# The head of each layer in a six-layer local-attention block: the second tile's products among the first's, and rounding on ScalarE in a ternary feed-forward

## The edit

In the ternary feed-forward the rounding of the product row (multiply by the inverse step, add 1.5 * 2^23) goes from DVE to ACT, which does it as an activation with a scale and a new constant as bias, ahead of its copy of the turned row. At the head of a layer:

- PE turns the second item's rows first, and makes the second item's queries between the two halves of the first's values, and the first half of the second's values after it has turned the first's queries; the first `step` no longer makes these two. The first's queries are turned into the second PSUM pair, not the first.
- ACT squares the first item's keys into a buffer of their own (`first_key_sq`, in space of `probs`), straight after the queries, with no wait for the queries' sum; the order of its other work in `start` changes with PE's.
- DVE sums the first keys' squares between the sine and the cosine products, and adds the two rotated parts of the first keys itself; POOL did that before, and still does for all other items. POOL's loop over tiles has its first tile taken out for it.

Left out of the diff are the constant `plus_round`, the counts of the waits on constants, and the starting counts of the semaphores `rounded` and `rotated`, which move with the operations.

```diff
@@ -736,7 +737,6 @@
             def round_h(item):
                 dve.wait_ge(h_ready[item.seq], item.this)
                 largest(1, item, h[item.seq][:])
-                round_row(1, item, h[item.seq][:])
             def add_down(item):
                 seq, tile = item.seq, stream_tile(stream, item)
                 dve.wait_ge(down_ready[seq], item.this)
...
@@ -766,6 +767,12 @@
                 act.activation(xqT[seq][:].rearrange("p c n -> p (c n)"), turned_x[seq], ACT.Identity,
                                bias=minus_round[:]).then_inc(xqT_copied[seq], 1)
 
+            def round_h(item):
+                seq = item.seq
+                act.wait_ge(steps_made[1][seq], item.this)
+                act.activation(h[seq][:], h[seq][:], ACT.Identity, scale=steps[1][seq][:], bias=plus_round[:])\
+                    .then_inc(rounded[1][seq], 1)
+
             def copy_hqT(item):
                 seq = item.seq
                 act.wait_ge(hT_ready[seq], item.this)
...
@@ -773,14 +780,14 @@
                 act.activation(hqT[seq][:].rearrange("p c n -> p (c n)"), turned[:, :, :].rearrange("p b n -> p (b n)"),
                                ACT.Identity, bias=minus_round[:]).then_inc(hqT_copied[seq], 1)
 
-            act.wait_ge(consts_made, 4)
-            pipeline(act, (1, silu_of_gate), (2, copy_xqT), (0, copy_hqT))
+            act.wait_ge(consts_made, 5)
+            pipeline(act, (1, silu_of_gate), (2, copy_xqT), (0, round_h), (0, copy_hqT))
 
         @block.tensor
         def _(pe):
             mm, tr = pe.matmul, pe.transpose
             start_counts(pe, xT_ready, gate_ready, up_ready, hT_ready, down_ready)
-            pe.wait_ge(consts_made, 4)
+            pe.wait_ge(consts_made, 5)
             pe.wait_ge(setup, 1)
             mm(low_banks[0][:, 0:3], ones[:], sums[:], start=True, stop=True).then_inc(total_ready, 1)
             pe.wait_ge(ternary, 3)
...
@@ -895,6 +902,8 @@
         oT_hi, oT_lo = [sb(f"oT_{part}", [P, INNER // P, P], F32R) for part in ("hi", "lo")]
 
         stage = probs[:, 0].rearrange("p i n -> p (i n)")[:, 0:SPLIT]
+
+        first_key_sq = probs[:, 1].rearrange("p i n -> p (i n)").rearrange("p (h d) -> p h d", d=HD)
 
         stats = [sb(f"stats{s}", [P, 6]) for s in range(SEQS)]
         moments = [sb(f"moments{s}", [P, 2]) for s in range(SEQS)]
...
@@ -1166,8 +1176,7 @@
 
             with pool.Fori(0, depth) as layer:
                 layer_tiles = pool.snap(layer * TILES + 1)
-                with pool.Fori(0, TILES) as t:
-                    before = pool.snap(layer_tiles + t)
+                def rotate_tile(t, before, adds_first_keys=True):
                     this = pool.snap(before + 1)
                     norms_before = pool.snap(before * NORM_OPS)
                     norms = pool.snap(this * NORM_OPS)
...
@@ -1178,8 +1187,13 @@
                         scale_by_norms(0, seq, this, norms)
                         pool.wait_ge(seeded[1][seq], this)
                         refine_norms(1, seq, norms_before)
-                        add_rotated(1, seq, this)
+                        if seq or adds_first_keys:
+                            add_rotated(1, seq, this)
                         scale_by_norms(1, seq, this, norms)
+
+                rotate_tile(0, layer_tiles, adds_first_keys=False)
+                with pool.Fori(1, TILES) as t:
+                    rotate_tile(t, pool.snap(layer_tiles + t))
 
                 def inverse_stds(before, this):
                     for seq in range(SEQS):
...
@@ -1248,14 +1262,19 @@
                 dve.tensor_tensor(rot[i][:], product, cos.to_broadcast([P, HEADS, HD]), ALU.mult)\
                     .then_inc(cos_done[i][item.seq], 1)
 
-            def sum_squares(i, item):
+            def add_first_keys(item):
+
+                dve.wait_ge(cos_done[1][item.seq], item.this)
+                dve.tensor_tensor(rot[1][:], rot[1][:], sin_part[1][:], ALU.add).then_inc(rotated[1][item.seq], 1)
+
+            def sum_squares(i, item, squares=sq):
 
 
                 seq, cols = item.seq, slice(i * HEADS, (i + 1) * HEADS)
                 s = sums[seq][:, cols]
                 dve.wait_ge(squared[i][seq], item.this)
                 dve.wait_ge(norm_step[i][seq], item.before * NORM_OPS)
-                dve.tensor_reduce(s, sq, AXIS_X, ALU.add).then_inc(summed[i][seq], 1)
+                dve.tensor_reduce(s, squares, AXIS_X, ALU.add).then_inc(summed[i][seq], 1)
                 dve.wait_ge(summed[i][seq], item.this)
                 dve.wait_ge(normed[i][seq], item.before)
                 dve.tensor_tensor(s, s, smallest[:], ALU.max).then_inc(floored_sums[i][seq], 1)
...
@@ -1344,12 +1363,15 @@
                                           ALU.subtract, ALU.mult).then_inc(xn_ready[seq], 1)
 
                 def start(first, second):
+                    split_xT(second)
                     dve.wait_ge(tables_scaled, all_scaled)
-                    for i in range(2):
-                        times_sin(i, first, None, pairs[i])
-                        times_cos(i, first, None, pairs[i])
-                        sum_squares(i, first)
-                    split_xT(second)
+                    times_sin(0, first, None)
+                    times_cos(0, first, None)
+                    sum_squares(0, first)
+                    times_sin(1, first, None, pairs[1])
+                    sum_squares(1, first, first_key_sq)
+                    times_cos(1, first, None, pairs[1])
+                    add_first_keys(first)
 
                 def step(previous, item, following, second):
                     last = item.before if item.seq == 0 else item.this
...
@@ -1430,6 +1452,12 @@
                 act.activation(xT_hi[item.seq], x_bank.rearrange("p (c n) -> p c n", c=KC), ACT.Copy)\
                     .then_inc(xT_copied[item.seq], 1)
 
+            def square_first_keys(item):
+                act.wait_ge(qk_ready[1][item.seq], item.this)
+                act.activation(first_key_sq.rearrange("p h d -> p (h d)"),
+                               pairs[1][:, :, :].rearrange("p b n -> p (b n)"), ACT.Square)\
+                    .then_inc(squared[1][item.seq], 1)
+
             def square(i, item, last, pair=pairs[0]):
                 act.wait_ge(qk_ready[i][item.seq], item.this)
                 if i:
...
@@ -1464,12 +1492,12 @@
                 act.wait_ge(v_copied[seq], item.this * 2)
                 act.dma_start(V[seq][1 - b][0:WINDOW], V[seq][b][0:WINDOW]).then_inc(v_mixed[seq], DMA)
 
-            def copy_qT(item, last):
+            def copy_qT(item, last, pair=pairs[0]):
                 act.wait_ge(qT_ready[item.seq], item.this)
                 if last:
                     act.wait_ge(scores_ready[1][last.seq], last.this)
                 act.activation(qT.rearrange("p c n -> p (c n)"),
-                               pairs[0][:, :, :].rearrange("p b n -> p (b n)"), ACT.Copy)\
+                               pair[:, :, :].rearrange("p b n -> p (b n)"), ACT.Copy)\
                     .then_inc(qT_copied[item.seq], 1)
 
             def copy_kT(item):
...
@@ -1523,22 +1551,25 @@
                     .then_inc(ffn_w_loaded, DMA)
 
                 def start(first, second):
-                    for i in range(2):
-                        square(i, first, None, pairs[i])
-                        seed_norms(i, first)
+                    copy_xT(second)
+                    square(0, first, None)
+                    square_first_keys(first)
                     copy_values(0, first)
+                    seed_norms(0, first)
+                    seed_norms(1, first)
+                    square(0, second, first)
                     copy_values(1, first)
-                    copy_xT(second)
                     act.wait_ge(wo_lo_done, layer + 1)
-                    copy_qT(first, None)
+                    copy_qT(first, None, pairs[1])
                     mix_values(first)
+                    copy_values(0, second)
 
                 def step(previous, item, following, second):
                     seq, this = item.seq, item.this
                     last = item.before if seq == 0 else this
                     if not following:
                         split_pieces = act.snap(layer * 3 + 3)
-                    if following:
+                    if previous and following:
                         square(0, following, item)
                     copy_kT(item)
                     if not following:
...
@@ -1670,9 +1701,9 @@
                 pe.wait_ge(normed[1][item.seq], item.this)
                 turn(2, rot[1][:].rearrange("p h d -> p (h d)"), kT_ready[item.seq])
 
-            def turn_q(item):
+            def turn_q(item, g=0):
                 pe.wait_ge(normed[0][item.seq], item.this)
-                turn(0, rot[0][:].rearrange("p h d -> p (h d)"), qT_ready[item.seq])
+                turn(g, rot[0][:].rearrange("p h d -> p (h d)"), qT_ready[item.seq])
 
             def scores(item, half, whole):
 
...
```

(29 more changed lines are left out.)

## What the kernel has to compute

```python
def _act_quant(x):                       # in the ternary feed-forward, on x and on gate * up
    scale = 127.0 / jnp.clip(jnp.max(jnp.abs(x), axis=-1, keepdims=True), 1e-05)
    return jnp.clip(jnp.round(x * scale), -128.0, 127.0) / scale

def attn_layer(x, Wqkv, qs, ksc, Wo):    # 16 heads of 64, window 64, six layers
    q, k, v = jnp.split(x @ Wqkv, 3, -1)             # each [2, 1024, 1024], then per head
    q, k = l2norm(q) * qs, l2norm(k) * ksc           # norm over the 64 numbers of a head
    q = q * cos * scale + rotate_half(q) * sin * scale
    k = k * cos * inv + rotate_half(k) * sin * inv
    return local_attention(q, k, v) @ Wo
for i in range(6):
    x = attn_layer(shift_tokens(x), ...) + x
    x = ffn_layer(shift_tokens(x), ...) + x
```

## Baseline

| what | value |
| --- | --- |
| median of 3 runs | 3388.46 us (3383.43 to 3389.48) |
| the profiled execution's own time | 3387.09 us |
| its span in the profile | 3384.7 us |
| PE busy | 3039.9 us (90%) |
| DVE busy | 2243.6 us (66%) |
| ACT busy | 1711.4 us (51%) |
| POOL busy | 1339.1 us (40%) |

### One profiled run, no edit

How to read it: one execution, slowest core, us unless ns; L and a number is a source line. 1 busy time by engine, 2 the same in 40 slices (tenths; PEclk the granted TensorE clock), 3 DMA queues, 4 the chain that set the end, 5 groups by cost and what they waited for, 6 DMA issues and landing times. The chain is left out here.

```text
span 3384.7 us, 81161 instructions
## 1 busy us (share of the span) xinstructions
PE 3039.9 (90%) x31028; PEld 2634.8 (78%) x31036; DVE 2243.6 (66%) x3551; ACT 1711.4 (51%) x2714; POOL 1339.1 (40%) x1693
## 2 busy tenths in 40 slices
PE   6757969999989999989999899999899999899997
PEld 5635848888978888978888888879788889688886
DVE  5696747776667766567775577765677665676764
ACT  3534535555545555545555455555455555454553
POOL 1011344444244444244443344442444443444432
PEclk8888979999999999999999999999999999999998
DMA  3000010001210001210002200011100011100022
GB/s 127 0 37 2 16 46 20 21 20 34 61 48 20 21 21 52 58 34 18 21 19 64 62 21 20 18 37 56 52 20 21 19 52 47 44 21 20 19 62 80
DMA packets 87508, 120.81 MB, mean 36 GB/s; under 512 B 12974, under 2 KB 71354, under 8 KB 83642
## 3 DMA queue, kind: packets, MB, share of 16 engines
q1 hardware_dynamic: 74298, 73.62, 7.2%
q10 hardware_dynamic: 12928, 42.91, 5.0%
HBM read 61.30 MB, written 4.19 MB: 19 GB/s over the span
## 5 line engine op out<-in xcount | busy, mean ns | idle before, releaser
L1141 POOL TENSOR_TENSOR rot<-rot,sin_part 128x1024 f32<-128x1024 f32 x192 | 457.2, 2381 | 537.1 <-DVE rot L1248 537.1
L1148 POOL TENSOR_TENSOR rot<-rot,inverse 128x1024 f32<-128x1024 f32 x192 | 365.6, 1904 | 21.3
L1488 ACT ACTIVATE probs<-probs 128x1024 f32<-128x1024 f32 x192 | 203.3, 1059 | 333.7 <-DVE probs L1272 333.7
L1641 PE MATMUL pair<-wqkv_hi,x_hi 128*128 128x512 f32 x768 | 324.3, 422 | 46.1 <-issue 38.1
L1750 PE MATMUL pair<-x_hi,w_hi 128*114 128x256 f32 (+1 forms) x1152 | 331.2, 287 | 10.2 <-DVE x_lo L1382 10.1
L1752 PE MATMUL pair<-x_hi,w_lo 128*114 128x256 f32 (+1 forms) x1152 | 326.5, 283 | 0.0
L1751 PE MATMUL pair<-x_lo,w_hi 128*114 128x256 f32 (+1 forms) x1152 | 325.5, 283 | 0.0
L1439 ACT ACTIVATE work<-pair 128x1024 f32<-128x1024 f32 x192 | 195.2, 1017 | 228.2 <-PE pair L1643 228.2
L1643 PE MATMUL pair<-wqkv_hi,x_lo 128*128 128x512 f32 x768 | 305.6, 398 | 0.0
L1642 PE MATMUL pair<-wqkv_lo,x_hi 128*128 128x512 f32 x768 | 303.7, 395 | 0.0
L1237 DVE TENSOR_TENSOR sin_part<-pair,layer_tables 128x512 f32<-128x512 f32 x192 | 131.8, 687 | 236.3 <-ACT work L1439 236.3
(11 more groups left out here) (245 smaller groups left out, 9120.5 us busy)
## 6 DMA issues: line engine op xcount, KB each, us to landing
V<-V ACTq DMA_DIRECT2D x96, 260.0 KB, 2.9
probs<-in_attn_w SPq DMA_DIRECT2D x48, 384.0 KB, 3.2
fw<-in_ffn_w ACTq DMA_DIRECT2D x6, 2140.0 KB, 9.0
xs<-stream SPq DMA_DIRECT2D x194, 64.0 KB
xs<-stream SPq DMA_DIRECT2D x194, 63.5 KB
attn_rest<-in_attn_w SPq DMA_DIRECT2D x7, 1152.0 KB, 5.2
layer_tables<-in_rope SPq DMA_DIRECT2D x7, 1024.0 KB, 6.2
xs<-stream SPq DMA_DIRECT2D x194, 0.5 KB
```

Of the source, the lines that this page charges most:

```text
L1141: pool.tensor_tensor(rot[i][:], rot[i][:], sin_part[i][:], ALU.add).then_inc(rotated[i][seq], 1)
L1148: pool.tensor_tensor(rot[i][:], rot[i][:], inv.to_broadcast([P, HEADS, HD]), ALU.mult)\
L1641: mm(out, hi[:, c, :], w_hi[:, c, :], start=(c == 0), stop=False)
```

## Forecast, written ahead of the run

TensorE, 90% busy, was taken to hold the steady state behind the heads, and VectorE the ternary loop. 41 us from six heads plus 8 us from the ternary stage made 49 us less, 3339 us; range 3322 to 3362.

## Measured

The kernel now needs 0.86% less time.

The changed kernel takes 3356.89 us (median of 4 runs, 3352.04 to 3362.33), against 3386.14 us for the kernel before in the same comparison (4 runs, 3383.43 to 3389.48). The ratio is 0.9914, with a 95% interval of 0.9894 to 0.9933: 29 us faster. The forecast was 49 us, so the direction was right and the size too large; the time lies inside the stated range of 3322 to 3362 us, near its slow end.

The account below looks back on a forecast made before the run.

Parts of the forecast that it names:

- The shorter head: Layer heads: second item's queries fill TensorE's 8.16 us wait, first keys turned 6 to 7.5 us earlier; 41 us over six.
- The step that failed: Behind each layer head: TensorE holds the steady state, so the head's gain of 6.8 us should stay.
- The ternary stage: Ternary feed-forward: taking 0.75 us off VectorE shortens the loop by 0.5 us a tile, 8 us over 16.
- The other side: Ternary loop through ScalarE costs 16 us, heads gain nothing as GpSimd and VectorE block each other: 3405 us; slower 0.04.

Follow-up runs that it names:

- head alone: The changed kernel with the rounding of the ternary product row put back on VectorE, layer heads as changed: 3359.16 us, ratio 0.9920 to the kernel before.

## Looking back

### Why the prediction was right in direction and too large

**The main cause.** The kernel is 29 us faster (3386.14 to 3356.89 us, ratio 0.9914) because in each of the six layer heads the way from the first item's queries to its scores became 6.1 us shorter: 23.6 us on average before (141.8 / 6), 17.6 after (105.4 / 6). Two moves carry it, and both are needed. With the second item's queries and values put back behind the first item's turned queries, the kernel took 3376.67 us and the way 21.9 us; with the first keys' rotated parts added by GpSimd again, 3379.95 us and 19.6 us. Either edit alone gives back 20 to 23 of the 29 us. Little more remains then than the ternary stage's part: the kernel before with only the rounding moved to ScalarE took 3380.09 us, 5.9 us less than before. The other parts of the new head, such as the buffer of their own for the first keys' squares and the new order of VectorE's sums, were not undone by themselves, so what they are worth is not shown.

The length of the way alone does not set the time. With GpSimd adding, the way was still 24.4 us shorter over six heads than before, and yet the kernel was no faster than with the ternary part alone, because 23.2 us were lost again elsewhere in the layers, much of it where TensorE's granted clock had fallen to 0.50 ("half clock", 1.2 instead of 2.4 GHz).

**The shorter head was forecast rightly.** The prediction put the second item's queries (2.7 us) into a wait of TensorE of 8.16 us, and had the first keys turned 6 to 7.5 us sooner through their own squares buffer and VectorE's addition. In the traces the wait shrank to 2.81 us, and keys are turned 4.8 us sooner after the layer's start in the second layer, and 6.3 us sooner after the first queries' squares in the third, whose start kept the full clock. The term was 6.8 us a head, measured 6.1: 4.7 us too much in six heads (41 against 36.3).

**The step that failed** is "the steady state behind it is held by PE, so this should stay". The forecast gave the changed clock no term. The steady state is held by TensorE, but TensorE's time is not fixed by its instructions: after a wait of some 2 us the same matmul takes 0.39 us in one kernel and 0.63 in the other, at a granted clock of 1.00 or 0.50 (2.4 or 1.2 GHz). Of the 36.3 us that the heads gained, 13.9 were handed back that way or beside it:

- From a layer's start to the squares of its first queries 5.3 us were lost over six heads. After the change TensorE begins the heads of layers 1, 2 and 6 at half clock; before, that of layer 1 alone. In layers 2 and 6 this follows waits of 1.79 and 1.94 us, where the kernel before waits 1.82 and 2.00 us and keeps the full clock; the first squares come 1.6 to 2.0 us later there than in layers 3 to 5. In layer 1 (layers are counted from 1) they come 1.4 us later than before, and there another wait goes with it: TensorE now turns the second item's rows first, and waits 3.23 us for their load. The forecast had no term for that.
- TensorE's loop over the items of a layer returns to its start for the first time between items 5 and 6 (counted from 0), and waits 2.2 to 2.7 us there in both kernels. Before, the clock stayed at 1.00 behind it in all six layers (the exponentials of items 5 and 6 24.0 us apart on average); after, it fell in five (25.5 on average over the six): 9.0 us. Against that stand 2.4 us won at the second return, where both kernels mostly fall.
- The first exponential came 1.1 us later after the scores, in layer 5 alone, where the scores ran at half clock.

The wait at the head of layer 1 after the change, from the timeline of TensorE:

```profile
466.20 0.69 PE L1665 MATMUL small<-ident,xs 128*128 128x128 f32 x2 [3.23 <-DMA xs<-stream]
466.54 0.78 PE L1672 MATMUL pair<-wqkv_hi,x_hi 128*128 128x512 f32 x1
```

The prediction treated waits of TensorE as time lost once. Here a wait can cost again behind its end, and the old head's long wait partly hid the half clock. In the head of layer 2 before, two stretches of time look like this (start and end, length, busy time of TensorE, its weight load, VectorE, ScalarE and GpSimd, then granted clock, DMA share, GB/s):

```profile
963.60:973.80 10.20, 4.74 (x16) 3.98 (x16) 4.15 (x6) 2.42 (x6) 7.43 (x10) 0.50 0.00 1
974.00:981.00 7.00, 5.83 (x37) 4.53 (x40) 1.67 (x3) 3.42 (x4) 0.05 (x1) 1.00 0.22 50
```

TensorE was idle until 969.06, so half speed cost nothing for the first 5.5 us of that stretch. In the rest of it, it did cost:

```profile
969.65 0.63 PE L1642 MATMUL small<-wqkv_lo,x_hi 128*128 128x512 f32 x1
...
972.21 1.83 PE L1657 MATMUL pair<-ident,rot 128*128 128x128 f32 x8
```

The same instructions take 0.39 and 1.03 us at full clock. So part of the 6.1 us a head, an estimate of 2 us from these durations, is half clock that the new order avoids; the forecast read these rows as work of a fixed length.

The Trainium skill, page "TensorE: Matmul & The Clock Gate", section "What's actually happening", says that the throttled state is the default and activity releases it, and that the watch on activity runs on by itself and does not start afresh with a kernel. The traces fit this, but no run here tests it: the same wait of 2.34 and 2.36 us ahead of the same matmuls was followed by a mean clock of 1.00 in one kernel and 0.62 in the other.

**What decides at which return the clock falls stays open.** It goes with the head, not with the moment in the run. Counted by items over 25 us apart across the return, in one profiled execution of each kernel: with the old head (before, with the ternary part alone, and with the loop's first round written out) the first return fell to half clock in 2 of 18 layers, with the new one (changed kernel, head alone, GpSimd adding the keys, first round written out) in 21 of 24, and with the second's queries left in the first step in 2 of 6. When the first round was written out for TensorE in both kernels, the first return was at another item and the same thing happened there; both became about 22 us faster (3363.15 and 3335.2 us) and the distance between them stayed at 28.0 us. Which property of the head sets it was not isolated.

**The ternary stage** was sized at 8 us, 0.5 us a tile. The steady tile fell from 6.24 to 5.60 us, 0.64, but not over the whole stage: the last two tiles took 9.3 us where they had taken 8.0, and from ScalarE's copy of the first turned row to that of the last it was 88.4 us before and 82.1 after, which is 6.3 us. ScalarE's rounding takes 1.23 us, where 1.1 had been assumed and VectorE needed 0.75; it pays all the same, since in the trace before VectorE was busy for 11.60 of the 12.48 us of two tiles.

**The other side** that the prediction named, VectorE and GpSimd holding each other up and TensorE waiting for the copied keys, is there in small: TensorE does wait 1.21 us for the keys' copy before the scores in each head, which it did not before. A step of GpSimd took 1.31 instead of 0.22 us beside VectorE's addition, 1.1 us more (shown below). Both together are at most 2.3 us a head and did not undo the gain.

In sum: 49 us forecast, less 4.7 us for the chain's size, 1.7 us for the ternary stage (8 against 6.3), 13.9 us handed back beside the chain and 0.7 us elsewhere, is the 28.0 us between the two profiles.

### What to carry to other kernels

Price a wait of TensorE with what comes behind it: in this kernel products moved into a wait of TensorE took 2.7 us there, and 5.1 us when they came after it at half clock. When a shorter chain gains less than its rows say, compare the duration of one repeated matmul (here 0.39 and 0.63 us) stretch by stretch in both traces before looking for a new wait. And an experiment that undoes one part of a change measures that part with its clock: undoing either of two parts took away 20 to 23 us of 29, so the parts' prices do not add up. A shorter way can even bring nothing: 24.4 us of it were still there with GpSimd adding, and the time was that of the ternary part alone (3379.95 and 3380.09 us).

### What the runs showed of the hardware that was not expected

VectorE and GpSimd held each other up here until the other's instruction had ended. Timelines of VectorE and GpSimd in the second layer's head after the change, in order of time:

```profile
951.94 2.39 POOL L1151 TENSOR_TENSOR rot<-rot,sin_part 128x1024 f32<-128x1024 f32 x1 [11.01 <-DVE rot L1262]
...
953.01 1.35 DVE L1280 TENSOR_TENSOR sums<-sums,smallest 128x16 f32<-128x16 f32 x1
...
956.13 1.90 POOL L1158 TENSOR_TENSOR rot<-rot,inverse 128x1024 f32<-128x1024 f32 x1
...
956.72 1.34 DVE L1280 TENSOR_TENSOR sums<-sums,smallest 128x16 f32<-128x16 f32 x1
...
959.23 1.31 POOL L1144 TENSOR_TENSOR newton<-three,newton 128x16 f32<-128x16 f32 x1
...
959.23 1.23 DVE L1268 TENSOR_TENSOR rot<-rot,sin_part 128x1024 f32<-128x1024 f32 x1
```

VectorE's maximum over 16 columns, 0.17 or 0.18 us elsewhere in the trace, takes 1.35 and 1.34 us and ends with GpSimd's instruction (954.36 and 954.33; 958.06 and 958.03). GpSimd's step over 16 columns, 0.22 us otherwise, takes 1.31 us and ends just after VectorE's addition. All the instructions in these pairs read two operands from SBUF. VectorE's sum of squares, which reads one, took 1.21 us (from 951.77) beside the first of these GpSimd instructions, as it did alone. The Trainium skill, page "SBUF — State Buffer", section "SBUF: two separate sides", says that GpSimd and VectorE share a pair of ports as an exclusive lock held for the whole instruction; the trace agrees. With GpSimd adding the first keys instead, that step of GpSimd took 0.22 us again, and the kernel was still 23 us slower.

TensorE's wait at its loop's first return, 2.2 to 2.7 us in each layer here, went away when the instructions of the first round were written out: items 5 and 6 then lay 21.4 us apart instead of 24.0 in the kernel before. That rewriting by itself made the kernel before 22 us faster, three quarters of what the whole change brought; 15.5 us of it came at that return, and 7.0 at the next one, where the clock now mostly stayed at 1.00.
